# A vision-transformer layer on one core: TensorE takes scores of two steps, then values of two, with four score banks and a ring of two

### Which function is being tuned?

```python
h = tok(x)              # y = relu(bn(conv1 x)); wdyn = conv2_w y; sum over 9 taps of shifted x * wdyn
n = layernorm(h)        # (4, 4096, 64)
q, k, v = n@Wq.T+bq, n@Wk.T+bk, n@Wv.T+bv
prob = softmax(q @ k.T / 8)            # rows with q[0]==0 or k[0]==0 masked out
h = h + (prob @ v) @ Wo.T + bo
n = layernorm(h)
probs = softmax(n @ gate_w + gate_b)   # 8 experts, the best one taken
# each token, while its expert has capacity (2560): relu(n@w1[e]+b1[e])@w2[e]+b2[e], times its prob
h = h + y
```

### Which lines change?

Scores have four banks (two steps), the ring has two, and the values come two steps behind. TensorE takes the scores of steps j and j+1, with the ring's first entry of j behind them, then the values of steps j-2 and j-1, then the other entries of j and those of j+1. A "t", "l" or "c" now takes one place in the ring and not two. The first group's maxima use all six banks as three pairs. In the gate's group the inverse root of the variance comes from ScalarE's square root and a reciprocal, in place of Newton steps on VectorE, and some entries stand in other steps.

```diff
-    LAG = 3
+    LAG = 2
-        "logits": ["A", "A", "A", "AA", "A", "A", "A", "AA", "A", "A", "AA", "AA", "ll", "", "", "", "c"],
+        "logits": ["A", "A", "AA", "AA", "A", "A", "A", "AA", "A", "AA", "AA", "ll", "", "", "", "", "c"],
-        "logits": {0: "q", 4: "post", 10: "X2", 11: "X3"},
+        "logits": {0: "q", 3: "post", 9: "X2", 10: "X3"},
-    RB = 4
-    SB = 1
+    RB = 2
+    SB = 2
-    CHOOSE = 13
+    CHOOSE = 12
@@ TensorE, group
-                for j in range(STEPS):
-                    (wait p_ready of the step before; the three pairs of scores, at j == 0 with weigh ahead of the third)
-                    early, late = split_entries(kind, j)
-                    for p, what, n in early:
-                        ring(im, g, base, p, what, n)
-                    if j > 0 and step >= LAG:
-                        weigh(step - LAG)
-                    what = bank_at(kind, j, t, more)
-                    ...
-                    for p, what, n in late:
-                        ring(im, g, base, p, what, n)
+                def high_low(j):
+                    step = t * STEPS + j
+                    if step >= SB:
+                        pe.wait_ge(p_ready, step - SB + 1)
+                    for v in range(2):
+                        for half, rows in enumerate(HALVES):
+                            pe.matmul(ps_s[:, 2 * (j % SB) + half, :], xT[rows, x, v, j * P:(j + 1) * P], q1[rows, t % 3, :],
+                                      start=(v == 0), stop=False)
+                ...
+                for j in range(0, STEPS, 2):
+                    high_low(j)
+                    if j == 0:
+                        high_low(1)
+                        ring_at(0, 0)
+                        pe.wait_ge(mrow_ready, t + 1)
+                        less_max(0)
+                        less_max(1)
+                    else:
+                        less_max(j)
+                        high_low(j + 1)
+                        less_max(j + 1)
+                        ring_at(j, 0)
+                    for i in range(2):
+                        if t * STEPS + j + i >= LAG:
+                            weigh(t * STEPS + j + i - LAG)
+                    for i in range(2):
+                        if i:
+                            ring_at(j + 1, 0)
+                        last_bank = own_bank(j + i, last_bank)
+                        ring_at(j + i, 1)
+                        if kind == "logits" and j + i == CHOOSE:
+                            pe.wait_ge(*m_read(im, g, last_bank))
+                            max_rows(t + 1)
@@ ScalarE, group: both Exps of a pair of steps, then take_o (at j0 == 0), then the banks of both
+                        if kind == "logits" and j == 7:
+                            root(KT + im - 1, N + 2 * QN, 2 * N)
@@ VectorE, between, kind "logits"
-                        newton(N + 2 * QN, 2 * N, 0)
-                        ... (parts 1 to 3)
+                        ln_inverse(KT + im - 1, N + 2 * QN, 2 * N)
```

More of the change, by code:

```diff
@@ L392, in a_bank, with first_pair @@
             return ps_a[:, at % RB, :]
+        def first_pair(a):
+            return ps_sa[:, 2 * (a % 3):2 * (a % 3) + 2, :]
         def a_pair(at):
@@ L658, in a_products, with first_products @@
                               xT[rows, x, 0, c * 512:(c + 1) * 512], start=True, stop=True).then_inc(a_full, 1)
+            def first_products(a):
+                qt, c = a % QT, a // QT
+                if a >= 2:
+                    pe.wait_ge(a_used, ONE * TAP_ENTRIES + max(0, 2 * (a - 2)))
+                for half, rows in enumerate(HALVES):
+                    pe.matmul(first_pair(a)[:, half, :], q1[rows, 0, qt * P:(qt + 1) * P],
+                              xT[rows, 0, 0, c * 512:(c + 1) * 512], start=True, stop=True).then_inc(a_full, 1)
             def tap_product(base, p, par, k, places=ONE):
@@ L754, in start @@
                         pe.wait_ge(xt_ready, 4)
-                    a_products(0, ONE * TAP_ENTRIES + 2 * a, 0, a)
+                    first_products(a)
                 max_rows(0)
@@ L841, in group @@
                         pe.wait_ge(p_ready, step - SB + 1)
-                    keys = slice(j * P, (j + 1) * P)
-                    for half, rows in enumerate(HALVES):
[L844 to L848, removed]
-                            weigh(step - LAG)
-                        pe.wait_ge(mrow_ready, t + 1)
@@ L851, in group @@
-                    for half, rows in enumerate(HALVES):
-                        pe.matmul(ps_s[:, 2 * (j % SB) + half, :], xT[rows, x, 0, keys], q2[rows, t % 2, :],
-                                  start=False, stop=True).then_inc(s_full, 1)
-                    early, late = split_entries(kind, j)
-                    for p, what, n in early:
-                        ring(im, g, base, p, what, n)
-                    if j > 0 and step >= LAG:
-                        weigh(step - LAG)
+                    for v in range(2):
+                        for half, rows in enumerate(HALVES):
+                            pe.matmul(ps_s[:, 2 * (j % SB) + half, :], xT[rows, x, v, j * P:(j + 1) * P], q1[rows, t % 3, :],
+                                      start=(v == 0), stop=False)
@@ L859, in group, with less_max, own_bank @@
+                def less_max(j):
+                    for half, rows in enumerate(HALVES):
+                        pe.matmul(ps_s[:, 2 * (j % SB) + half, :], xT[rows, x, 0, j * P:(j + 1) * P], q2[rows, t % 2, :],
+                                  start=False, stop=True).then_inc(s_full, 1)
+                def own_bank(j, last):
                     what = bank_at(kind, j, t, more)
                     if what:
-                        pe.wait_ge(*m_read(im, g, last_bank))
+                        pe.wait_ge(*m_read(im, g, last))
@@ L862, in group, with ring_at @@
                         bank(im, g, what)
-                        last_bank = what
-                    for p, what, n in late:
+                    return what or last
+                def ring_at(j, which):
+                    for p, what, n in split_entries(kind, j)[which]:
                         ring(im, g, base, p, what, n)
-                    if kind == "logits" and j == CHOOSE:
-                        pe.wait_ge(*m_read(im, g, last_bank))
-                        max_rows(t + 1)
+                for j in range(0, STEPS, 2):
[22 more added lines that the diff above has]
+                            max_rows(t + 1)
@@ L1036, in group @@
                 t = im * G + g
[L1037 to L1044, removed]
-                    what = bank_at(kind, j, t, more)
-                    if what:
-                        bank(im, g, kind, what, base)
-                    if j == LAG - 1 and t > 0:
-                        take_o(t - 1)
+                for j0 in range(0, STEPS, 2):
+                    for j in (j0, j0 + 1):
+                        step = t * STEPS + j
+                        act.wait_ge(s_full, 2 * (step + 1))
+                        if step >= R32:
+                            act.wait_ge(av_done, step - R32 + 1)
+                        act.activation(p32[:, j % R32, :], ps_s[:, 2 * (j % SB):2 * (j % SB) + 2, :], ACT.Exp,
+                                       scale=SCALE).then_inc(p_ready, 1)
+                    if j0 == 0 and t > 0:
+                        take_o(t - 1)
+                    for j in (j0, j0 + 1):
+                        what = bank_at(kind, j, t, more)
+                        if what:
+                            bank(im, g, kind, what, base)
+                        if kind == "logits" and j == 7:
+                            root(KT + im - 1, N + 2 * QN, 2 * N)
                 if kind == "logits":
@@ L1056, in finish @@
                 take_o(B * G - 1)
-                root(KT, N + SOON, 2 * N)
+                root(KT + B - 1, N + SOON, 2 * N)
                 take_x2(B - 1, KT, base - count["last"], "last")
@@ L1443, in maxima @@
                     for a in range(a0, a1):
-                        reduce_a(0, ONE * TAP_ENTRIES + 2 * a, a)
+                        dve.wait_ge(a_full, ONE * TAP_ENTRIES + 2 * a + 2)
+                        dve.tensor_reduce(mx[:, a % QT, 2 * (a // QT):2 * (a // QT) + 2], first_pair(a), AX.X, ALU.max).then_inc(a_used, 2)
                 ln_inverse(2, 2 * QN, 3 * QN)
@@ L1534, in between @@
                 elif kind == "logits":
+                    if j == 4:
+                        ln_mean(im - 1, 1, 3)
                     if j == 5:
-                        ln_mean(im - 1, 1, 3)
-                    if j == 6:
                         ln_centre(im - 1, 1, 3)
                         ln_squares(im - 1, 1, 3)
-                    if j == 7:
+                    if j == 6:
                         ln_var(im - 1, 1, 3)
+                        dve.sem_inc(var_ready, 1)
                     if j == 8:
-                        newton(N + 2 * QN, 2 * N, 0)
[L1544 to L1547, removed]
```

(5 more changed lines are left out.)

### Where does the old version spend its time?

How to read it: one execution, slowest core, us unless ns; L and a number is a source line. 1 busy time by engine, 2 the same in 40 slices (tenths; PEclk the granted TensorE clock), 3 DMA queues, 4 the chain that set the end, 5 groups by cost and what they waited for, 6 DMA issues and landing times. The chain is left out here.

```text
span 1666.6 us, 24641 instructions
## 1 busy us (share of the span) xinstructions
PE 1492.7 (90%) x8943; PEld 725.1 (44%) x8943; DVE 1186.4 (71%) x1906; ACT 686.9 (41%) x828; POOL 482.4 (29%) x447
## 2 busy tenths in 40 slices
PE   4569999999999999998999999999999998298872
PEld 1234444445344444454444444444444444276651
DVE  5876788876887888768878887777556764167662
ACT  1124444444444444444444444444444443044440
POOL 4711222101024443010234420104200000757776
PEclk8569999999999999999999999999999999599996
DMA  8100000200000002000000000000000000245530
GB/s 313 51 1 1 1 1 1 52 1 1 26 7 11 10 11 68 1 1 26 6 7 7 7 12 1 1 26 18 11 1 1 1 1 26 60 117 141 140 107 1
DMA packets 35123, 53.15 MB, mean 32 GB/s; under 512 B 9391, under 2 KB 28360, under 8 KB 33468
## 3 DMA queue, kind: packets, MB, share of 16 engines
q1 hardware_dynamic: 26128, 42.79, 8.5%
q0 software_dynamic: 8640, 8.77, 1.7%
q10 hardware_dynamic: 236, 0.01, 0.0%
HBM read 27.81 MB, written 28.15 MB: 34 GB/s over the span
## 5 line engine op out<-in xcount | busy, mean ns | idle before, releaser
L1043 ACT ACTIVATE p<-ps_sa 128x1024 f32<-128x1024 f32 x512 | 523.9, 1023 | 659.5 <-PE ps_sa L852 657.0
L1309 DVE TENSOR_REDUCE mx<-ps_sa 128x2 f32<-128x1024 f32 x512 | 621.8, 1223 | 240.5 <-PE ps_sa L657 224.7
L771 PE MATMUL ps_o<-p,xn 128*64 128x512 f32 x2048 | 551.7, 618 | 0.5 <-ACT oT L995 0.3
L844 PE MATMUL ps_sa<-q,xT 64*128 64x512 f32 x1024 | 252.6, 490 | 7.8 <-ACT p L1043 6.6
L530 POOL DMA_INDIRECT slots_x<-xw,put_at x128 | 129.4, 1011 | 428.7 <-DVE put_at L1683 236.7
L657 PE MATMUL ps_sa<-xT,q 64*128 64x512 f32 x1024 | 214.6, 415 | 13.9 <-DVE mx L1309 11.1
L844 PEld LDWEIGHTS ps_sa<-q,xT 64*128 64x128 f32 x1024 | 95.7, 183 | 277.2 <-ACT p L1043 245.5
L852 PE MATMUL ps_sa<-q,xT 64*128 64x512 f32 x1024 | 205.8, 398 | 0.0
L846 PE MATMUL ps_sa<-q,xT 64*128 64x512 f32 x1024 | 202.9, 392 | 0.0
L771 PEld LDWEIGHTS ps_o<-p,xn 128*64 128x64 f32 x2048 | 101.5, 135 | 184.3 <-issue 175.2
L605 POOL DMA_INDIRECT out<-p,add_at x142 | 145.2, 1023 | 58.2 <-issue 40.6
(11 more groups left out here) (231 smaller groups left out, 1326.4 us busy)
## 6 DMA issues: line engine op xcount, KB each, us to landing
slots_x<-h SPq DMA_DIRECT2D x16, 650.0 KB, 10.7
h<-in_experts SPq DMA_DIRECT2D x72, 130.0 KB
xm<-slots_x SPq DMA_DIRECT2D x72, 130.0 KB
xh<-in_x SPq DMA_DIRECT2D x8, 528.0 KB, 5.7
xc<-in_x SPq DMA_DIRECT2D x8, 512.0 KB, 7.4
out<-h SPq DMA_DIRECT2D x4, 1024.0 KB, 3.8
out<-p,add_at POOLq DMA_INDIRECT x142
slots_x<-xw,put_at POOLq DMA_INDIRECT x128, 2.2
```

The costliest lines, as they stand in the source:

```text
L771: mm = pe.matmul(ps_o[D * i:D * (i + 1), :], xn[:, t // G % 2, 2 * j + i, :], p32[:, j % R32, i * 512:(i + 1) * 512], start=(j == 0), stop ...
L844: pe.matmul(ps_s[:, 2 * (j % SB) + half, :], xT[rows, x, 0, keys], q1[rows, t % 3, :], start=True, stop=False)
L1043: act.activation(p32[:, j % R32, :], ps_s[:, 2 * (j % SB):2 * (j % SB) + 2, :], ACT.Exp, scale=SCALE).then_inc(p_ready, 1)
L1309: dve.tensor_reduce(mx[:, a % QT, 2 * (a // QT):2 * (a // QT) + 2], a_pair(base + p), AX.X, ALU.max).then_inc(a_used, 2)
```

### How long did it take before?

| | |
|---|---|
| time, median of 3 | 1670.07 us |
| profiled execution, time | 1668.44 us |
| profiled execution, span | 1666.6 us |
| TensorE (PE) busy | 1492.7 us (90%) |
| VectorE (DVE) busy | 1186.4 us (71%) |
| ScalarE (ACT) busy | 686.9 us (41%) |
| granted clock from 140 to 1400 us, in the stretches read | 1.00 |
| PE and DVE busy in 200 to 240 us | 40.00 and 32.90 us |
| PE and DVE busy in 440 to 480 us (a gate's group) | 36.55 and 33.16 us |
| reductions of the ring (DVE L1309) | 512, 1223 ns each |
| Exp (ACT L1043) | 512, 1023 ns each |

### What was predicted before the run?

TensorE was taken to bound the kernel where the change acts. The 1670 us before, plus 80 for taps groups, 15 for keys and gate groups and 10 for VectorE's layer-norm work, gave 1775 us, range 1720 to 1810.

### Faster or slower?

Change in run time: +12.1%.

The kernel went from 1670.65 us (four runs, 1669.94 to 1671.34) to 1873.19 us (four runs, 1870.73 to 1875.20): a ratio of 1.121, interval 1.119 to 1.123. It is 202 us slower.

The account below looks back on a forecast made before the run.

Parts of the forecast that it names:

- TensorE bounds attention, and changing between scores and values costs 0.35 us per two steps, 90 us in all: In attention TensorE shows no idle time; halving the changes between scores and values saves 0.35 us per two steps, 256 times.
- A turn of the ring takes 1.90 us for a reduction and 2.06 us for a double tap: With two banks, product start to VectorE start 0.53 us, reading 1.23 us (two taps 1.39), then an estimated 0.14 us back.
- Twelve groups with taps lose 80 us: Each taps group gains 2.8 us and loses 1.4 + 5.7 + 2.5 us in ring waits, some 6.7 us longer.
- Plain, norm and root groups come out even: In these 13 groups, 0.35 us gained per two steps against 0.2 us stalled and no double maxima charged: about even.
- Groups with the keys' work and the gate's lose 2 to 3 us each, 15 us: Keys and gate groups of attention each become 2 to 3 us longer, 15 us in all.
- VectorE's other work adds 10 us: VectorE's 1.4 us layer-norm operations, now able to delay a TensorE product directly, add perhaps 10 us.
- ScalarE's root moves little: In the gate's group, moving the root to ScalarE changes the time little; no size was given.

### Why the direction was right and the size was not

The main cause: the change pays for its two extra score banks with two banks of the ring, through which the row maxima, the convolution's taps and the gate's logits go from TensorE to VectorE. With two banks VectorE must read one pair of maxima, or two taps, before TensorE may write the next. Put alone into the old kernel, the ring of two banks took 1835.12 us against 1668.32 us in the same comparison, 167 us. And with the reductions of the changed kernel cut from 1.23 to 0.29 us, by reading an eighth of the columns, it took 1657.81 us and not 1873.19, where the same cut took only 34 us off the kernel before.

Point by point:

- **TensorE bounds attention, and changing between scores and values costs 0.35 us per two steps, 90 us in all.** The mechanism is right and the size was somewhat high. With the reductions cut in both kernels a plain group (one that carries nothing but maxima) takes 34.93 us in the paired order and 36.99 in the old one, 2.06 us per 16 steps or 0.26 us per two; carried over to all 32 groups, an estimate, about 66 us. The Trainium skill states under "TensorEngine Tiling (Array Packing)", section "Key Properties", that changing the tiling mode drains TensorE. The trace fits: between pairs of 64-row products 0.23 us pass, and 0.32 us before the first value product.
- **A turn of the ring takes 1.90 us for a reduction and 2.06 us for a double tap.** Right within 0.1 us: 1.91 to 2.00, and 2.08 us, were measured, and with the ring of two alone, in the old order, 1.81 and 2.07 us.
- **Twelve groups with taps lose 80 us.** This is where the prediction failed most: they lost 134.5 us, 11.2 each and not 6.7. The waits it counted, 9.6 us a group, were there (9.4 us idle). What it left out is what the waits bring with them. First the clock: it fell from 1.00 to 0.50 behind waits, for 5.4 us per taps group, and a pair of 64-row products took 0.43 us instead of 0.23. With the waits filled by products of no use only 0.9 us of it were left, and a taps group was 2.07 us shorter. Second, TensorE does not resume free of charge: values behind a maxima product that had waited start 0.44 us after it, and not 0.32; what that costs in all was not isolated. Third, the gain of the order was smaller than assumed, by 0.7 us.
- **Plain, norm and root groups come out even.** This failed too. They lost 2.5, 2.5 and 2.9 us each, 34 us in thirteen. Two ordinary steps are close to even, 4.31 us against 4.28 (the prediction's own terms, 0.35 us gained and 0.2 stalled, give 4.13). But every one of these groups has a place where two pairs of maxima stand together, and the prediction charged such a place, at 1.6 us, to the groups with taps alone. Here it left TensorE idle for 2.3 us in a plain group and 1.5 to 1.6 us in a norm or root group; and in norm and root groups TensorE then waited another 1.6 and 2.2 us for the row maximum of the next group, which VectorE found later (all such waits together: 22.0 us, and 7.3 before).
- **Groups with the keys' work and the gate's lose 2 to 3 us each, 15 us.** They lost 8.7 and 5.2 us, 42 us in six. They have such places as well: TensorE's idle time in each rose by 5.3 and 4.2 us. About 10 us of each were spent at the low clock, but what that cost is open: with the waits filled the gate's groups spent 2.3 us there and were only 0.4 us shorter.
- **VectorE's other work adds 10 us.** It does delay products directly: in a gate's group TensorE waited 1.86 us for one reduction that VectorE started only after the residual of the group before, a copy of 0.43 us and a layer-norm sum of 0.68 us. In the changed kernel 41 of the 102 waits of over 0.25 us for a maxima reduction were for one that began more than 0.7 us after its product, where 0.53 us is usual. That makes up about 24 us of waits, an estimate from the timelines; no run takes this work away.
- **ScalarE's root moves little.** Not tested by itself. With the reductions cut in both kernels the gate's group takes 38.92 us in the changed one and 40.08 in the old order, so no large loss hides there.

The clock, as the windows of the kernel after show it (stretch, its length, then busy us of TensorE, its weight loads, VectorE, ScalarE and GpSimd, granted clock, and DMA):

```profile
889.00:895.00 6.00, 4.38 (x28) 1.91 (x24) 4.27 (x4) 2.15 (x3) 0.00 (x0) 1.00 0.00 0
...
897.00:899.00 2.00, 2.00 (x10) 1.73 (x12) 1.23 (x1) 0.09 (x1) 0.00 (x0) 0.50 0.00 0
...
903.00:905.00 2.00, 0.86 (x8) 0.38 (x4) 1.88 (x4) 1.76 (x2) 0.00 (x0) 1.00 0.46 197
905.00:907.00 2.00, 1.27 (x6) 0.58 (x8) 1.88 (x3) 1.46 (x2) 0.00 (x0) 0.86 0.78 328
907.00:909.00 2.00, 2.00 (x8) 0.31 (x4) 1.97 (x3) 0.00 (x0) 0.00 (x0) 0.50 0.00 0
```

And what TensorE did in the second of these stretches (timeline; eight value products take 1.94 us at the full clock):

```profile
905.73 0.50 PE L661 MATMUL ps_sa<-xT,q 64*128 64x512 f32 x2 [1.86 <-DVE mx L1346]
906.15 3.45 PE L784 MATMUL ps_o<-p,xn 128*64 128x512 f32 x8
```

Twice TensorE was idle for over a quarter of the time, once with a wait of 1.50 us and once with one of 1.86 us, and then found itself at 1.2 GHz and not 2.4. In the groups with taps the clock fell behind clusters, as of 0.3, 1.0 and 1.4 us within 5 us. But the two waits of a plain group, 0.8 and 1.5 us within 5 us, were not followed by a fall, so a wait's length alone does not tell. A stretch of busy TensorE at half clock looks healthy in its busy share. The Trainium skill describes such a case in "TensorE: Matmul & The Clock Gate", section "A second HAM failure mode: psum-queue depth-cycling": short idle times between groups of matmuls, from cycling through PSUM banks, make the clock swing. The trace agrees, with 141 us at the low clock; filling the waits with products of no use cut that to 46 us and the time by 32 us.

As a sum over attention: idle time of TensorE rose by 180 us (23 to 203) and its busy time by 30 us, 210 in all. The 30 us are estimated further: the low clock cost at most about half its 137 us more, 68 us, the order gives about 66 us, and 28 us are left to the restarts behind waits and the stretched values. Filling the waits gave 32 us for 95 us less at the low clock, a third and not a half, so the clock's part may be smaller and the rest larger.

What stays open is the exact share of VectorE's other work in the loss of the ring alone (167 us, against a forecast of about 110): by the estimate from its timelines about 41 us of waits are reductions that came late. It also stays open why, with two banks, the paired order took 38 us more than the old one (1873.19 against 1835.12 us) and not less. Two things differ in the traces: TensorE was idle for 203 us and not 139, and at the low clock for 141 us and not 38.

### What carries over to other kernels?

A ring of buffers that lets one pair be written while another is read hid nearly all of the reader's time here (14 us of idle time at the maxima products); halving it turned the reader's time plus both handovers (here 1.23 + 0.53 + about 0.14 us) into a lower bound for the distance of any two entries, so price a bank swap by walking the ring's entries in order and not by either engine's busy share (VectorE was busy 71% before the change, and still became the pace). Walk every kind of group: a place that costs 2.3 us was missed here because it was looked for in one kind alone. Add to the waits counted this way what they bring: a lower clock for TensorE where they come in clusters, and the restart. Where an order of instructions saves a little at every step (0.13 us here) and needs banks, take them from where entries are rare and not adjacent.

### What was not expected of the hardware?

- Waits of only 0.3 to 2.2 us went ahead of a halved clock of TensorE again and again: 141 us at the low clock in the 1461 us of attention, against 4 us before.
- Useless products in the waits made the kernel faster by 32 us.
- Shortening VectorE's reductions in the kernel before, where TensorE was busy for 90% of the span, took 34 us off the time (1668.32 to 1633.94): the average hid the start (11 us), the keys groups (1.5 us each) and the gate's groups (3.9 us each), in which VectorE was on the path.
